# A six-layer local-attention transformer in two slots: the second slot's projections begin 40 rounds after the first's, where they began 4 rounds after

## The chip, the core and the metric

The kernel runs on one core of a Trainium2 chip. The metric is device time in microseconds (us) of one execution. Five engines take part, each with its own queue of instructions that it works off strictly in order, and they tell each other of finished work by semaphores: PE (TensorE, matrix products and transposes), ACT (ScalarE, functions and copies out of the accumulation banks), DVE (VectorE, elementwise and reductions), POOL (GpSimd, elementwise on the working memory) and SP (SyncE, which issues DMAs).

## What is computed

A float32 model of four layers. Each is `x = x + attention(layer_norm(x)) + ffn(layer_norm(x))`, on 8 sequences of 512 tokens with 128 features. In the second layer the "ffn" half is itself a transformer of six layers, and it is the part that the change touches:

```python
def attn_layer(x, Wqkv, qs, ksc, Wo):
    q, k, v = jnp.split(x @ Wqkv, 3, -1)          # 16 heads of 64
    q, k = l2norm(q) * qs, l2norm(k) * ksc
    q = q * cos * scale + rotate_half(q) * sin * scale
    k = k * cos * inv + rotate_half(k) * sin * inv
    out = local_attention(q, k, v)                # windows of 32, one window back
    return out @ Wo

def ffn_layer(x, g, bln, W1, b1, W2, b2):
    a, gate = jnp.split((layer_norm(x) * g + bln) @ W1 + b1, 2, -1)
    return a * gelu(gate) @ W2 + b2

for i in range(6):
    x = attn_layer(shift_tokens(x), ...) + x
    x = ffn_layer(shift_tokens(x), ...) + x
```

(shortened; `shift_tokens` moves half of the features by one token.) The other layers hold a windowed attention, two state-space scans, a mixture of experts and an attention across heads; the change leaves them alone.

## The kernel before, in words

`l1_transformer` (from L880) computes the six-layer transformer. Its two **slots** work on different sequences: slot 0 on sequences 0, 2, 4, 6 and slot 1 on 1, 3, 5, 7, layer after layer, each with buffers and four accumulation banks of its own. A sequence has four **tiles** of 128 tokens. The work of a slot is cut into small steps, and each step of a tile touches one engine, or two or three:

- **front** of a tile (`fronts`, from L919): `proj 0` and `proj 1` (PE: queries and keys), `square` (ACT: squares and a copy), `norms` (DVE: sums of squares), `root` (DVE: 13 small operations, a reciprocal square root), `scale` (DVE, L1307), `rotate` (POOL two products, L1267, beside DVE one product, L1313), `turn` (PE: 16 transposing matmuls in pairs, L1100), `q_ev` and `k_ev` (ACT), `v_mm` and `v_ev` (PE and ACT, values, twice).
- **back** of a tile (`backs`, from L955): `scores` (PE), `lower` (DVE: maximum and subtraction, L1316, L1318), `exp` (ACT, L1241), `p_turn` (PE, and DVE's sum L1322), `p_ev` (ACT, L1245), `sum` (PE), `norm` (DVE, L1330), `o_turn` (PE), `o_ev` (ACT), `out` (PE), `x_add` (DVE, L1335).
- after the fourth tile the **FFN** of the sequence: `f_mm`, `f_ev`, `f_turn`, `f_norm` (DVE: layer norm with a root, L1340 to L1349), `n_turn`, `n_ev`, then three times `hid` (PE), `gate` (ACT, GELU, L1255) and `hmul` (DVE, L1358), and `f_out` (PE) and `f_add` (DVE, L1361).

The order of all steps is made before any instruction is issued. The four generators of L996, `backs(0)`, `fronts(0)`, `backs(1)`, `fronts(1)`, are asked in turn, one step each; one such turn is a **round**. The steps land in the list `order`, and every engine's queue is that list with the steps that it has a part in. The only conditions are on the list: a back waits for its front, a front may be one tile ahead (`scored`), and the values' buffer must be free (`v_free`), which it is after `sum`, and for the fourth tile only after `f_out`, since the FFN uses it. `late` lets `OFFSET` rounds pass before the first step of `fronts(1)`.

A tile takes 14 rounds, an FFN 16, a sequence 72. Counted on the list, slot 0's FFNs begin (`f_mm`) at rounds 70, 142, 214 and so on, and slot 1's at 74, 146, 218, to 1730. The whole list has 1746 rounds. Semaphore counts are taken from the list, so the order on each engine is fixed by it.

The loads of tables by ACT (`ACT_TABLE_LOAD`) are put in by the build where a function follows one of another table: exp at L1241 and GELU at L1255 are such a pair.

Of the kernel before, what the change touches and what calls it, by code (L numbers as in the profile page):

```python
# [879 lines left out]
def l1_transformer(c, ins, xn):  # L880
# [3 lines left out]
    with ExitStack() as ctx:  # L884
# [34 lines left out]
        def fronts(s):  # L919
            st = state[s]  # L920
            for l in range(DEPTH):
                while l not in loads:
                    yield
                if ("fold", l) not in order:
                    order.append(("fold", l))
                for b in range(s, NB, 2):
                    order.append(("shift_mm", (l, b)))
                    yield
                    order.append(("shift_ev", (l, b)))
                    yield  # L930
                    for t in range(TPS):
                        it = (l, b, t)
                        for names in ([("proj", 0)], [("square", 0)], [("proj", 1)], [("square", 1), ("norms", 0)], [("norms", 1), "root", ("scale", 0)],
                                      [("rotate", 0)], [("scale", 1), ("turn", 0)]):
                            order.extend((name, it) for name in names)
                            yield
                        while st["scored"] < st["fronts"]:
                            yield
                        order.extend((("q_ev", it), (("rotate", 1), it)))
                        yield  # L940
                        order.append((("turn", 1), it))
                        yield
                        order.append(("k_ev", it))
                        yield
                        while not st["v_free"]:
                            yield
                        for v in range(2):
                            order.append((("v_mm", v), it))
                            yield
                            order.append((("v_ev", v), it))  # L950
                            yield
                        st["v_free"] = False
                        st["fronts"] += 1

        def backs(s):  # L955
            st, tile = state[s], 0
            for l in range(DEPTH):
                entered[l] += 1
                if entered[l] == 2 and l + 1 < DEPTH:
                    loads.append(l + 1)  # L960
                for b in range(s, NB, 2):
                    for t in range(TPS):
                        it = (l, b, t)
                        while st["fronts"] == tile:
                            yield
                        tile += 1
                        order.append(("scores", it))
                        st["scored"] += 1
                        yield
                        for name in ("lower", "exp", "p_turn", "p_ev", "sum"):  # L970
                            order.append((name, it))
                            if name == "sum" and t < TPS - 1:
                                st["v_free"] = True
                            yield
                        for name in ("norm", "o_turn", "o_ev", "out"):
                            order.append((name, it))
                            yield
                        order.append(("x_add", it))
                    for name in ("f_mm", "f_ev", "f_turn", "f_norm", "n_turn", "n_ev"):
                        order.append((name, (l, b)))  # L980
                        yield
                    for j in range(3):
                        for name in ("hid", "gate", "hmul"):
                            order.append(((name, j), (l, b)))
                            yield
                    order.append(("f_out", (l, b)))
                    st["v_free"] = True
                    yield
                    order.append(("f_add", (l, b)))

        def late(steps, n):
            for _ in range(n):
                yield
            yield from steps

        units = [backs(0), fronts(0), backs(1), late(fronts(1), OFFSET)]  # L996
        while units:
# [370 lines left out]
        c.barrier()  # L1368


OFFSET = 4


def layer1(c, ins, x):
# [916 lines left out]
```

## Time and profile before

| | |
|---|---|
| time, median of 3 runs | 12674.28 us (12662.69 to 12681.07) |
| profiled execution, its own time | 12664.25 us |
| its span, first to last instruction | 12663.0 us |
| the transformer in it | from about 2040 to 7492 us |
| mean granted TensorE clock | 0.886 |
| PE, DVE, ACT, POOL busy | 80%, 69%, 38%, 32% of the span |

A row of the timeline gives the start, the time taken, engine, line, operation, what is written and read, and in brackets how long the engine was idle ahead of it and who ended that. A row of the windows gives a stretch, its length, and each engine's busy time with its count of instructions, then the granted clock. "issue" is idle time for which the profile shows no releaser.

### The profile page before, as it was taken

Reading aid. Unit: us, or ns where it says so; the run is one execution under the profiler, and the core shown is the slowest. Engines: PE = TensorE matmul, PEld = TensorE weight load, DVE = VectorE, ACT = ScalarE, POOL = GpSimd, SP = SyncE. Lnnn points to the kernel's source line nnn. Section 1 sums busy time; section 2 is a strip of 40 time slices with the busy share of each in tenths; the row PEclk is TensorE's granted clock in tenths of the full one; section 3 lists DMA queues with packets and bytes.
Section 4 is the critical chain, followed back from the end, with each engine's and each line's share of the span. In section 5 each row is a group of like instructions: output and inputs, shape, how many; then the busy total and the mean of one; then the engine's idle time right before and its main releaser. Section 6 shows DMA issues by size and latency. Waiting matters only on the chain. (4 is left out here: it accounts for less than half of the span.)

```text
span 12663.0 us, 246383 instructions
## 1 busy us (share of the span) xinstructions
PE 10112.9 (80%) x108631; PEld 6924.6 (55%) x108631; DVE 8679.3 (69%) x12407; ACT 4856.9 (38%) x9045; POOL 4113.7 (32%) x1555
## 2 busy tenths in 40 slices
PE   5655877888888888888888858888888888799856
PEld 4432324555555555555555536777777777444324
DVE  4577777566565666656666549999999999533343
ACT  4422233444444444444444434444444444211211
POOL 0000001222222222222222218888888888100000
PEclk8866888999999999999999979999999999899967
DMA  0000000000000000000000000000000000100000
GB/s 8 1 2 3 0 0 20 2 2 11 2 2 10 2 2 10 2 2 11 2 2 2 2 8 1 1 1 1 1 1 1 1 1 1 21 1 1 3 2 7
DMA packets 44669, 48.41 MB, mean 4 GB/s; under 512 B 16059, under 2 KB 40009, under 8 KB 42828
## 3 DMA queue, kind: packets, MB, share of 16 engines
q1 hardware_dynamic: 43596, 32.64, 1.0%
q8 instruction: 852, 13.96, 0.5%
q14 instruction: 221, 1.81, 0.0%
HBM read 30.51 MB, written 2.10 MB: 3 GB/s over the span
## 5 line engine op out<-in xcount | busy, mean ns | idle before, releaser
L1582 POOL TENSOR_TENSOR E<-K,X 128x2048 f32<-128x2048 f32 (+9 forms) x768 | 2722.6, 3576 | 673.9 <-DVE EV L1615 346.0
L1267 POOL TENSOR_TENSOR B<-raw,rot 128x512 f32<-128x512 f32 x768 | 1386.8, 1833 | 4032.0 <-DVE raw L1307 4032.0
L1566 ACT ACTIVATE E<-E 128x512 f32<-128x512 f32 (+63 forms) x4096 | 1355.8, 408 | 1681.0 <-DVE E L1606 1681.0
L1505 PE MATMUL ps<-ident,E 128*128 128x128 f32 (+15 forms) x10240 | 1374.1, 290 | 449.8 <-ACT E L1566 448.2
L108 PE MATMUL ps<-qkv,xsT 128*64 128x512 f32 (+1 forms) x4608 | 1573.4, 637 | 152.7 <-ACT V L1237 124.7
L1505 PEld LDWEIGHTS ps<-ident,E 128*128 128x128 f32 (+15 forms) x10240 | 1180.6, 138 | 553.1 <-ACT E L1566 510.9
L1606 DVE TENSOR_TENSOR E<-E,ps 128x2048 f32<-128x2048 f32 (+9 forms) x768 | 1315.6, 1713 | 6.5 <-POOL E L1582 6.5
L1615 DVE TENSOR_TENSOR EV<-E,ps 128x2048 f32<-128x2048 f32 (+9 forms) x768 | 1305.7, 1700 | 0.4 <-PE ps L1505 0.3
L1505 PE MATMUL ps<-ident,EV 128*128 128x128 f32 (+15 forms) x10240 | 1292.0, 279 | 0.0
L1505 PEld LDWEIGHTS ps<-ident,EV 128*128 128x128 f32 (+15 forms) x10240 | 1147.8, 134 | 31.4
L1100 PE MATMUL ps<-ident,A 128*128 128x128 f32 x3072 | 851.0, 312 | 325.5 <-issue 304.5
L113 PE MATMUL ps<-ident,E 128*128 128x128 f32 x4160 | 640.7, 306 | 401.7 <-DVE E L424 197.3
L108 PEld LDWEIGHTS ps<-qkv,xsT 128*64 128x64 f32 (+1 forms) x4608 | 473.8, 163 | 793.5 <-issue 547.8
L113 PEld LDWEIGHTS ps<-ident,E 128*128 128x128 f32 x4160 | 533.9, 157 | 651.4 <-DVE E L424 222.0
L1100 PE MATMUL ps<-ident,B 128*128 128x128 f32 x3072 | 841.2, 309 | 0.0
L1100 PEld LDWEIGHTS ps<-ident,A 128*128 128x128 f32 x3072 | 499.1, 162 | 362.2 <-issue 357.2
L1307 DVE TENSOR_TENSOR raw<-raw,inv 128x1024 f32<-128x1024 f32 x384 | 649.0, 1690 | 17.7 <-DVE inv L867 0.4
L1237 ACT ACTIVATE V<-ps 128x1024 f32<-128x1024 f32 x384 | 393.8, 1025 | 687.1 <-PE ps L108 687.0
L1224 ACT ACTIVATE qT<-ps 128x1024 f32<-128x1024 f32 x192 | 196.8, 1025 | 1097.0 <-PE ps L1100 1097.0
L1864 DVE TENSOR_TENSOR h<-g,ps 128x512 f32<-128x512 f32 x256 | 176.1, 688 | 619.9 <-ACT g L1854 619.9
L1313 DVE TENSOR_TENSOR A<-raw,rot 128x1024 f32<-128x1024 f32 x384 | 538.6, 1403 | 6.1 <-issue 0.2
L1294 DVE TENSOR_REDUCE ss<-B 128x16 f32<-128x1024 f32 x384 | 457.1, 1191 | 102.7 <-ACT B L1218 102.7
(394 smaller groups left out, 16131.2 us busy)
## 6 DMA issues: line engine op xcount, KB each, us to landing
qkv<-in_L_ffn_Wqkv SPq DMA_DIRECT2D x6, 1536.0 KB
wo<-in_L_ffn_Wo SPq DMA_DIRECT2D x6, 512.0 KB
wo<-in_L_attn_Wo SPq DMA_DIRECT2D x128, 4.0 KB
wd<-in_L_ffn_w_down SPq DMA_DIRECT2D x2, 1024.0 KB, 17.1
out<-x SPq DMA_DIRECT2D x1, 2048.0 KB
w<-in_L_ffn_W SPq DMA_DIRECT2D x6, 341.0 KB
taps<-in_L_attn_conv_w SPq DMA_DIRECT2D x2, 512.0 KB
w<-in_L_ffn_W SPq DMA_DIRECT2D x12, 64.0 KB
```

What stands on the lines that cost most here:

```text
L108: return c.pe.matmul(out, lhsT, rhs, start=start, stop=stop, skip_group_check=True)
L113: return c.pe.transpose(out, in_, c.ident[0:k, 0:k])
L1100: i = e.matmul(c.ps[:, bk + h // 4, (h % 4) * P:(h % 4 + 1) * P], sl[term][:, j, 2 * h:2 * h + 2, :].rearrange("p a d -> p (a d)"), c.iden ...
L1267: i_ = e.tensor_tensor(sl["B"][:, j, :, o:o + 32], sl["raw"][:, j, :, i:i + 32], w["rot"][:, 2 + j, t, o:o + 32].unsqueeze(1).to_broadcast ...
L1294: e.tensor_reduce(ss[:, j, :], B[:, j, :, :], AX.X, ALU.add).then_inc(own.up())
L1307: e.tensor_tensor(raw[:, j, :, :], raw[:, j, :, :], inv[:, j, :].unsqueeze(2).to_broadcast([P, HEADS, HD]), ALU.mult).then_inc(unit)
L1313: e.tensor_tensor(A[:, j, :, :], raw[:, j, :, :], w["rot"][:, j, t, :].unsqueeze(1).to_broadcast([P, HEADS, HD]), ALU.mult).then_inc(cosines)
L1505: i = c.pe.matmul(c.ps[0:r, sl["bank"] + bank, q:q + P], by_key(buf, nk, n)[:, k, q:q + r], c.ident[:, :], start=k0 + k == 0 and q == 0, s ...
L1566: i = e.activation(E[:, k, 0:seen(k0 + k)], E[:, k, 0:seen(k0 + k)], ACT.Exp)
L1582: e.tensor_tensor(E, keys.unsqueeze(2).to_broadcast(shape), bound.unsqueeze(1).to_broadcast(shape), ALU.subtract).then_inc(differences)
L1606: e.tensor_tensor(E, E, c.ps[:, sl["bank"] + Q_BANK, 0:n].unsqueeze(1).to_broadcast([P, nk, n]), ALU.mult).then_inc(scaled)
L1615: e.tensor_tensor(by_query(Vs[it % VB], nk, n), by_query(Es[it % EB], nk, n), values.unsqueeze(2).to_broadcast([P, nk, n // HH, HH]), ALU. ...
```

## The change

```diff
-OFFSET = 4
+OFFSET = 40
 ...
         units = [backs(0), fronts(0), backs(1), late(fronts(1), OFFSET)]
```

Nothing else differs: the same steps are issued, each with the same instructions, apart from the table loads. Counted on the list, it has now 1782 rounds; slot 0's FFNs still begin at 70, 142, 214, and slot 1's at 110, 182, 254, to 1766. What stands side by side in a round is other work.

ACT's queue around one FFN, before: slot 0's and slot 1's FFN of the sequences 4 and 5 of a layer (L1255 is `gate`, L1241 `exp`, L1218 and L1219 `square`, L1237 `v_ev`, L1248 `n_ev`):

```order
L1248 ACTIVATE E<-ps,gb 128x512
L1210 ACTIVATE fT<-ps 64x512
L1211 ACTIVATE fT<-ps 64x511
L1255 ACT_TABLE_LOAD
L1255 ACTIVATE PT<-ps,b_1 128x512
L1248 ACTIVATE E<-ps,gb 128x512
L1255 ACTIVATE PT<-ps,b_1 128x512 x2
L1255 ACTIVATE PT<-ps,b_1 85x512
L1255 ACTIVATE PT<-ps,b_1 128x512
L1237 ACTIVATE V<-ps 128x1024
L1255 ACTIVATE PT<-ps,b_1 85x512
```

The six gates of the two slots follow one another behind one table load. The same queue now, around an FFN of slot 1, beside a tile of slot 0:

```order
L1255 ACT_TABLE_LOAD
L1255 ACTIVATE PT<-ps,b_1 128x512
L1218 ACTIVATE B<-ps 128x1024
L1219 ACTIVATE raw<-ps 128x1024
L1241 ACT_TABLE_LOAD
L1241 ACTIVATE E<-E 128x1024
L1218 ACTIVATE B<-ps 128x1024
L1219 ACTIVATE raw<-ps 128x1024
L1255 ACT_TABLE_LOAD
L1255 ACTIVATE PT<-ps,b_1 128x512
L1245 ACTIVATE PT<-ps 128x1024
L1255 ACTIVATE PT<-ps,b_1 85x512
```

The other slot's `square` and `exp` stand between the gates, and the second gate has a table load of its own. In all, ACT has 71 loads at L1255 and 70 at L1241, where it had 24 and 23.

DVE's queue now, from the first `hmul` (L1358) of such an FFN of slot 1, beside slot 0's tile (L1294 is `norms`, L1299 the first operation of `root`):

```order
L1358 SCALAR_TENSOR_TENSOR V<-ps,b_1,PT 128x512
L1316 TENSOR_REDUCE m<-ps 128x16
L1318 TENSOR_TENSOR E<-ps,m 128x2x8x64
L1294 TENSOR_REDUCE ss<-B 128x16
L1322 TENSOR_REDUCE den<-E 128x16
L1324 RECIPROCAL den<-den 128x16
L1294 TENSOR_REDUCE ss<-B 128x16
L1299 TENSOR_SCALAR ss<-ss 128x32
```

and before, in the same place of the queue:

```order
L1358 SCALAR_TENSOR_TENSOR V<-ps,b_1,PT 128x512 x3
L1358 SCALAR_TENSOR_TENSOR V<-ps,b_1,PT 85x512
L1358 SCALAR_TENSOR_TENSOR V<-ps,b_1,PT 128x512
L1361 TENSOR_TENSOR xn<-xn,ps 128x512
L1358 SCALAR_TENSOR_TENSOR V<-ps,b_1,PT 85x512
L1361 TENSOR_TENSOR xn<-xn,ps 128x512
```

Before, one `hmul` followed the other on DVE. Now a whole `lower`, two `norms`, the sum of exponentials, `root` (12 operations more behind the last row shown) and `scale` of the other slot stand between two of them.

## Rows read from the trace of the kernel before

**Rows 1.** The page, busy time of the engines
```profile
PE 10112.9 (80%) x108631; PEld 6924.6 (55%) x108631; DVE 8679.3 (69%) x12407; ACT 4856.9 (38%) x9045; POOL 4113.7 (32%) x1555
```
**Rows 2.** `f_add` (DVE, L1361): count, duration min/median/max in ns, first and last start
```profile
L1361 DVE TENSOR_TENSOR xn<-xn,ps x48: 686/689/690, 2286.6 to 7491.0; 128x512 f32<-128x512 f32 x48
```
**Rows 3.** Windows: 72 rounds, three tiles of them, the other 30 rounds
```profile
2788.00:3015.00 227.00, 187.75 (x3144) 127.60 (x3144) 144.95 (x266) 98.20 (x106) 57.71 (x33) 0.92 0.05 14
2788.00:2928.60 140.60, 117.84 (x2268) 83.20 (x2268) 94.49 (x156) 65.29 (x69) 40.23 (x24) 0.94 0.01 2
2928.60:3015.00 86.40, 69.91 (x876) 44.41 (x876) 50.46 (x112) 32.91 (x37) 17.47 (x10) 0.90 0.11 33
```
**Rows 4.** Groups by line, 2000 to 7500 us: busy us, mean ns; idle before, releaser
```profile
L1267 POOL TENSOR_TENSOR B<-raw,rot 128x512 f32<-128x512 f32 x768 | 1386.8, 1833 | 4032.0 <-DVE raw L1307 4032.0
L1100 PE MATMUL ps<-ident,A 128*128 128x128 f32 x3072 | 851.0, 312 | 325.5 <-issue 304.5 <-POOL B L1267 20.1
...
L113 PE MATMUL ps<-ident,E 128*128 128x128 f32 x3264 | 464.9, 287 | 204.4 <-DVE E L1349 167.5 <-DVE E L1330 34.9 <-ACT E L1241 1.8
...
L113 PE MATMUL ps<-ident,xn 128*128 128x128 f32 x384 | 60.6, 282 | 64.5 <-DVE xn L1335 39.4 <-DMA qs<-in_L_ffn_k_scale 25.1
...
L1255 ACT ACT_TABLE_LOAD x24 | 30.8, 1283 | 0.4
```
**Rows 5.** Timeline, the wait of `turn 0` for POOL in a tile
```profile
2834.26 5.66 POOL L1267 TENSOR_TENSOR B<-raw,rot 128x512 f32<-128x512 f32 x3
...
2836.59 0.45 PE L1100 MATMUL ps<-ident,A 128*128 128x128 f32 x1 [3.10 <-issue]
...
2842.89 0.27 PE L1100 MATMUL ps<-ident,A 128*128 128x128 f32 x1
```
**Rows 6.** Timeline, PE and ACT of a tile: `out`, `v_mm`, `scores`, `proj`, `square`
```profile
2846.36 1.95 PE L108 MATMUL ps<-wo,PT 128*128 128x128 f32 x16
...
2848.23 1.94 PE L108 MATMUL ps<-qkv,xsT 128*64 128x512 f32 x8
...
2850.10 0.61 PE L108 MATMUL ps<-l1mask,ident_bf 128*128 128x512 bf16 x2
...
2852.36 3.85 PE L108 MATMUL ps<-qkv,xsT 128*128 128x512 f32 x12
...
2856.85 1.02 ACT L1219 ACTIVATE raw<-ps 128x1024 f32<-128x1024 f32 x1
...
2858.83 1.98 PE L108 MATMUL ps<-qkv,xsT 128*128 128x512 f32 x4 [1.60 <-ACT V L1237]
```
**Rows 7.** Timeline, DVE of a tile: `lower`, `norms`, sum, `norms`, `root`, `scale`, `rotate`
```profile
2852.46 1.23 DVE L1316 TENSOR_REDUCE m<-ps 128x16 f32<-128x1024 f32 x1 [3.84 <-PE ps L108]
...
2856.07 1.22 DVE L1322 TENSOR_REDUCE den<-E 128x16 f32<-128x1024 f32 x1
...
2858.69 0.18 DVE L1299 TENSOR_SCALAR ss<-ss 128x32 f32<-128x32 f32 x1
...
2861.52 1.23 DVE L1307 TENSOR_TENSOR raw<-raw,inv 128x1024 f32<-128x1024 f32 x1
2862.78 1.23 DVE L1313 TENSOR_TENSOR A<-raw,rot 128x1024 f32<-128x1024 f32 x1
```
**Rows 8.** Timeline of an FFN: table load, `f_norm`, `n_turn`, `gate`, `hmul`, `hid`, `f_out`
```profile
2943.03 1.28 ACT L1255 ACT_TABLE_LOAD   x1
...
2946.13 0.89 DVE L1340 BATCH_NORM_STATS2 st<-ps 128x6 f32<-128x128 f32 x4 [5.54 <-PE ps L113]
...
2951.35 1.11 PE L113 MATMUL ps<-ident,E 128*128 128x128 f32 x4 [5.26 <-DVE E L1349]
...
2957.76 0.69 ACT L1255 ACTIVATE PT<-ps,b 128x512 f32<-128x512 f32 x1 [1.16 <-PE ps L108]
...
2958.48 0.75 DVE L1358 SCALAR_TENSOR_TENSOR V<-ps,b,PT 128x512 f32<-128x512 f32 x1 [1.09 <-ACT PT L1255]
2959.28 0.30 PEld L108 LDWEIGHTS ps<-E,w 128*128 128x128 f32 x2 [0.71 <-DVE V L1358]
...
2961.10 0.83 PE L108 MATMUL ps<-w,V 128*128 128x128 f32 x6
...
2966.11 1.94 PE L108 MATMUL ps<-qkv,xsT 128*64 128x512 f32 x8
```

## The prediction, made before the changed kernel ran

> **What bounds the kernel now.** The page says PE 80%, DVE 69%, ACT 38%, POOL 32% [rows 1]: no engine is full, and PE is the fullest. The change works in the transformer alone, so I leave the page there and first look for its beat. Slot 0's `f_add` comes first at 2286.6 us, and the last of slot 1, 23 sequences later, at 7491.0 [rows 2]: 5204.4 / 23 = 226 us for the 72 rounds of a sequence pair. The windows cut one such period: 227.0 us, of which three tiles (42 rounds) take 140.6, 3.35 a round, and the 30 rounds with the FFNs 86.4 [rows 3]. PE is busy for 84% of the tiles and 81% of the rest. So the FFN stretch, which looks like the serial part, is nearly as well filled as the attention: PE waits 39 us in a period, 23 in the tiles and 16 in the rest.
>
> What does PE wait for? The groups by line [rows 4]: 325.5 us ahead of `turn` (L1100), whose releaser is mostly not shown, but which starts as POOL's products end [rows 5]; 167.5 for the FFN's `f_norm` (L1349); 39.4 for `x_add`. The first is a chain: `square 1`, then on DVE `norms`, `root`, `scale`, then POOL two products of 1.83 us, then `turn 0`. It is 2.0 + 1.2 + 2.8 + 1.2 + 2 x 1.83 = 10.9 us long, and PE has only the other slot's steps to lay beside it. The program is bound by two chains that take turns in four in-order queues; **what counts is what stands between the links of a chain in each queue.**
>
> **What the change moves.** It removes and adds no arithmetic and no DMA: SP's queue and the weights' waits stay. Three things move.
>
> Prices first. PE at its high level, from the distances of starts: `out` 1.87, `v_mm` 1.87, `scores` 2.26, `proj` 1.72 [rows 6]; a `turn` of 16 matmuls 1.75, from 0.11 between starts. ACT: `square` with its copy 2.0, any other copy 1.0. DVE: `lower` 2.5, a `norms` 1.2, the sum 1.5, `root` 2.83 (2858.69 to 2861.52), `scale` 1.23 [rows 7], 1.7 in the mean beside POOL. FFN: `f_norm` 5.1 (2946.13 to 2951.2), `gate` 0.69, `hmul` 0.75, `f_out` 5.1 (2961.0 to 2966.1) [rows 8].
>
> *How I cost an order.* I walk the four queues round by round on paper: a step begins when its engine is free and its inputs are there, 0.1 us after. As a control I walked the order of before. It gives 45.5 us for a tile's 14 rounds (trace 46.9, a third of 140.6) and 81.9 for the other 30 (trace 86.4): 218.4 for the period against 227.0, 4% short, since I let PE run at its high clock throughout. The error is small and should be much the same on both sides, so I use differences.
>
> *The FFN beside a tile* (2 x 16 rounds of the 72). This is where the gain should be, and it is small. Take slot 1's FFN beside slot 0's tile. Time zero is the end of a `turn 0` of slot 0. `f_mm` runs at 3.6, `f_norm` 7.2 to 12.3, `n_turn` after it (PE idle 1.5, where before it waited 5.26 [rows 8]: a gain), `hid 0` 14.7, `gate 0` behind its table load at 17.1, `hmul 0` to 18.6, `hid 1` to 23.8. Now ACT's order is exp, square, gate: `exp` waits for the other slot's `lower` (20.5 to 23.0), `square 1` ends at 26.0, and `gate 1`, ready at 23.9, runs behind a second table load at 27.3 to 28.0. On DVE `hmul 1` stands behind `norms`, `root` and `scale`, which end at 30.95, so it ends at 31.7. PE had done the other slot's `p_turn` at 25.0 and has `hid 2` next: **it idles 6.8 us**, and `sum` and `turn 0` of the other slot stand behind `hid 2`. Stretch: 44.2 us. Slot 0's FFN beside slot 1's tile: `f_norm` now stands ahead of the other slot's `lower` on DVE, `exp` (13.0) ahead of `square 1` on ACT, so `scale 0` ends only at 21.0, POOL at 24.8, and `turn 0` waits 4.9 us. Stretch: 45.2 us.
>
> *Both in attention, slot 1 ahead by 4* (24 rounds). 40 rounds behind is, past an FFN, 32 ahead, and 32 = 2 x 14 + 4. Thirteen rounds of it walk to 43.7 us, the same beat as before within 2 us. But as a sequence begins, its `shift` puts slot 1's front 2 rounds later, and for one tile the fronts are 2 rounds apart, not 4: slot 0's `norms`, `root` come in DVE's queue ahead of slot 1's `scale 1`, and `turn` of both slots wait in turn for one POOL. These 11 rounds walk to 45.1 us, where 11 mean rounds of before walk to 33.4, and with their heavier PE work (32 us of it) perhaps 36.
>
> *Both in attention, slot 1 ahead by 2* (16 rounds, 40 = 3 x 14 - 2): backs 2 rounds apart, with slot 0's `shift` fronts at 4: 54.5 us.
>
> Sum: 43.7 + 45.1 + 44.2 + 54.5 + 45.2 = 232.7 on paper against 218.4: **+14.3 us a period.** Both slots are under way in rounds 40 to 1742, 1702 / 72 = 23.6 periods: +338 us.
>
> *The ends.* 36 rounds at the start now hold slot 0 alone, and 36 at the end slot 1 alone. One slot by itself takes its own chain, some 35 us for a tile's 14 rounds: 80 us at the start; at the end ten rounds with a front (25), ten of a last back (16), an FFN (26): 67. Against that the rounds with both shrink from 1738 to 1702, 36 x 3.15 = 113 us. Net +34. Bounds: 36 rounds more at the paired beat are +113; with PE never waiting alone it would be -20.
>
> *Table loads.* 94 more by the build's order, at 1.283 us [rows 4]: 121 us of ACT, which is 38% busy. Those I walked through are partly hidden (the load runs while the function waits for its input, as at 2943.03 [rows 8]) and stand in the sum. If none were hidden, +121; if all, 0; I add nothing. ScalarE: Activation LUTs, in the Trainium skill ("What ACT_TABLE_LOAD costs"), puts a switch at about 2.66 us, the load of 1283 ns and a drain of 1380. By that rule 94 switches would be 250 us of ACT and the upper end 130 us higher. The trace agrees on the load; of a drain ahead of it nothing is seen, the idle time before all 24 loads is 0.4 us in sum.
>
> Total: 338 + 34 = +372 on the profiled execution's own 12664.25, which stands 10 us below the median of 12674.28 and inside the runs. I forecast 13036 us.
>
> **The rivals.** *(a) It overlaps as meant: faster.* The place is the FFN: its waits for `f_norm` and `x_add` (167.5 + 39.4 us [rows 4]) go under the other slot's tile, and the tiles keep their beat. Gain 207, ends +34: 12491 us. It decides if DVE's work of the other slot does not come between `hmul j` and `hid j+1`, less than about 1.5 us per link. For it speaks the low DVE busy time of the FFN; against it that DVE, where the FFNs stand together, is free for exactly this chain, and that the order printed above now has lower, norms, root and scale in the middle of it. *(b) Levelling.* If only PE's fill counts, the whole period goes at the tiles' 84%: PE's 187.75 busy us [rows 3] / 0.838 = 224.0, -3 a period, -71, and +34 for the ends: 12627, and with the ends at their bound 12706. So this case straddles no change. *(c) Half.* The lags of 2 cost less than walked, as `root` and POOL leave room: half of +14.3, 169 + 34: 12867. *(d) Worse.* The walk's 4% is not the same on both sides: PE's longer idle times, 5 to 8 us, drop it to 1.2 GHz oftener. After a wait of 3.1 us the matmuls of a `turn` take 0.45 instead of 0.27 us [rows 5] and the 16 lose 1.7. With one more such loss a tile pair, 96 x 1.7 = 163, and half of the loads in the way, 60: 13259. *(e) It does not do what it says.* "Half a sequence" would be 36 of the 72 rounds, and 40 is no multiple of the 14 of a tile; the list has slot 1's FFNs at 110, 182, 254 between slot 0's at 70, 142, 214, so that part is done, but the lag inside a tile isn't chosen. That is in the sum.
>
> **The numbers.** Forecast 0.62 (its own range 12880 to 13180), (c) 0.12, (d) 0.12, (a) 0.08, (b) 0.06. A measurement of this kernel can tell some 0.2%, 25 us, from no change. All of forecast, (c), (d) and a third of (b) are slower: 0.87, rounded; faster (a) and a third of (b): 0.10; the same 0.03. The range from 12760 to 13260 leaves out (a), (b) and the outer parts of (c) and (d), about 2 in 10.
>
> **What would show it.** The windows of a period should give 240 us where they gave 227, DVE and PE busy times as before, so a lower share; the groups by line more idle time ahead of `turn` (325.5 to over 500 us) and less for L1349 (167.5 to under 80); a wait of about 7 us of PE for an L1358 (`hmul 1`) in every second FFN; 71 and 70 table loads; the granted clock in the transformer not above 0.92. I am wrong if the period is under 227 us, if the `hmul` wait isn't there, or if the stretches with an FFN beside a tile take less than 40 us for 16 rounds.

## The result, and the profile after

The changed kernel takes 13173.72 us (median of 4 runs, 13171.71 to 13185.61) against 12672.02 (4 runs): a ratio of 1.0398, 95% interval 1.038 to 1.0416. It is 502 us slower, where 372 were forecast. Its profiled execution has a span of 13172.5 us, 509.5 more than before.

The period first. The rows of `f_add` after the change answer to [rows 2]:

```profile
L1361 DVE TENSOR_TENSOR xn<-xn,ps x48: 686/687/689, 2276.9 to 8002.0; 128x512 f32<-128x512 f32 x48
```

Slot 0's 24 `f_add`s end from 2277.6 to 7919.3 us: 23 periods of 245.3 us. In the trace of before they end from 2287.2 to 7483.1, 225.9 us each. That is +19.4 a period and +446 in all; the first ends 10 us earlier and slot 1's last comes 83 us behind slot 0's, where it came 9 behind: the ends make +65, and 446 + 65 = 511, which is the growth from 2000 us to the last `f_add`.

The windows of the changed kernel, the whole transformer and one period cut at slot 0's last `x_add`, its `f_add`, slot 1's last `x_add`, its `f_add`, and slot 0's next last `x_add` (16, 24, 16 and 16 rounds; columns as in [rows 3]):

```profile
2000.00:8002.70 6002.70, 4700.22 (x75493) 3197.65 (x75491) 3419.03 (x6251) 2490.86 (x2637) 1343.33 (x774) 0.87 0.02 5
2471.30:2520.10 48.80, 39.16 (x460) 24.59 (x459) 23.61 (x54) 17.97 (x20) 7.93 (x4) 0.90 0.01 2
2520.10:2614.50 94.40, 72.02 (x1448) 51.67 (x1445) 62.50 (x99) 40.16 (x42) 26.92 (x15) 0.87 0.01 2
2614.50:2660.40 45.90, 37.68 (x474) 24.97 (x474) 23.64 (x54) 21.47 (x23) 7.77 (x6) 0.89 0.01 1
2660.40:2714.30 53.90, 43.42 (x771) 30.20 (x768) 31.74 (x51) 24.29 (x25) 12.99 (x8) 0.91 0.01 2
```

The same stretch of the kernel before:

```profile
2000.00:7491.70 5491.70, 4504.21 (x75462) 3013.93 (x75460) 3434.50 (x6248) 2356.16 (x2543) 1388.52 (x774) 0.92 0.02 5
```

The 511 us are in two parts. PE is **busy** 196 us longer (4504 to 4700) with the same matmuls, at a granted clock of 0.87 instead of 0.92: more of its work ran at 1.2 and less at 2.4 GHz. And it **waits** 315 us longer: 5491.7 - 4504.2 = 987.5, 6002.7 - 4700.2 = 1302.5. Which waits, the groups by line say (2000 to 8000 us, against [rows 4]):

```profile
L1100 PE MATMUL ps<-ident,A 128*128 128x128 f32 x3072 | 941.2, 335 | 637.3 <-issue 608.6 <-POOL B L1267 18.8 <-ACT qT L1224 9.8
...
L113 PE MATMUL ps<-ident,E 128*128 128x128 f32 x3264 | 494.2, 301 | 352.4 <-DVE E L1330 191.1 <-ACT E L1241 95.7 <-DVE E L1349 64.4
...
L108 PE MATMUL ps<-E,w 128*128 128x512 f32 (+1 forms) x576 | 386.3, 807 | 157.6 <-DVE V L1358 140.1 <-ACT E L1248 17.4
L108 PE MATMUL ps<-kT,qT 64*32 64x64 f32 (+1 forms) x30720 | 352.8, 215 | 55.2 <-issue 55.2
L108 PE MATMUL ps<-V,PT 64*32 64x64 f32 x24576 | 318.1, 247 | 9.1 <-ACT PT L1245 5.5 <-issue 3.2
...
L1255 ACT ACT_TABLE_LOAD x71 | 91.1, 1283 | 1.3
L1241 ACT ACT_TABLE_LOAD x70 | 89.8, 1283 | 1.3
```

One row of before that [rows 4] does not have, `sum`, with idle time ahead of it for which no releaser is shown:

```profile
L108 PE MATMUL ps<-V,PT 64*32 64x64 f32 x24576 | 319.6, 231 | 192.8 <-issue 192.8
```

The wait for the FFN's layer norm (L1349) shrank from 167.5 to 64.4 us, which is what an FFN beside a tile can give. The wait of `turn` (L1100) nearly doubled from 325.5 to 637.3, `o_turn` waits 191 us for `norm` (L1330), where it waited 35, `p_turn` 96 for `exp` (L1241), where it waited 2, and the FFN's `hid` 140 for `hmul` (L1358), where no such wait is listed. Against that stand three gains: the idle time inside `sum` went from 192.8 to 9.1 us, that of the projections (`proj` and `v_mm`, mostly behind `v_ev`) from 152.7 to 60.3, and that behind `x_add` from 39.4 to 0.4. So `turn` and `sum` together went from 518 to 646 us: the doubling of `turn` alone overstates the loss.

The last of these is the wait that was walked on paper. DVE of the changed kernel in slot 1's FFN beside a tile of slot 0, and then PE:

```profile
2884.13 1.22 DVE L1316 TENSOR_REDUCE m<-ps 128x16 f32<-128x1024 f32 x1 [4.30 <-PE ps L108]
...
2890.36 0.18 DVE L1299 TENSOR_SCALAR ss<-ss 128x32 f32<-128x32 f32 x1
...
2893.18 1.22 DVE L1307 TENSOR_TENSOR raw<-raw,inv 128x1024 f32<-128x1024 f32 x1
2894.32 0.74 DVE L1358 SCALAR_TENSOR_TENSOR V<-ps,b,PT 128x512 f32<-128x512 f32 x1
```
```profile
2889.25 1.04 PE L113 MATMUL ps<-ident,E 128*128 128x128 f32 x8
2895.12 3.30 PE L108 MATMUL ps<-E,w 128*85 128x512 f32 x4 [4.83 <-DVE V L1358]
```

Its gate was done at 2891.53, but on DVE `root` and `scale` of slot 0 stand ahead of `hmul 1`; it starts at 2894.32, and PE, which has `hid 2` next, idles 4.83 us. This wait is there in all 24 FFNs of slot 1, 5.8 us in the mean and 6.27 in most, and in none of slot 0. The four matmuls of `hid 2` behind it take 3.6 us in the mean, where those of slot 0's `hid 2`, without a wait, take 1.95: the wait is paid a second time by the low clock.

The longest waits of PE lie in the 24 rounds between the FFNs. All of them over 0.7 us in the window 2520.1 to 2614.5:

```profile
2540.98 0.45 PE L1100 MATMUL ps<-ident,A 128*128 128x128 f32 x1 [3.29 <-issue]
2556.99 0.45 PE L1100 MATMUL ps<-ident,A 128*128 128x128 f32 x1 [7.70 <-issue]
2596.07 1.97 PE L113 MATMUL ps<-ident,E 128*128 128x128 f32 x8 [5.29 <-DVE E L1330]
2608.50 0.45 PE L1100 MATMUL ps<-ident,A 128*128 128x128 f32 x1 [5.42 <-issue]
```

Four waits, 21.7 us, and behind each the matmuls start at the low clock (those of `turn` take 0.45 us, not 0.27, and the eight of `o_turn` 1.97, where they took 1.04 at 2889.25).

### The profile page after: what moved, and what is told of

It is laid out like the page before. It is cut to its first block and busy times, and to the rows that moved or that the text cites. A ratio compares the mean times of both kernels' runs of the same rounds, so it can differ in the third digit from the quotient of the medians.

```text
span 13172.5 us, 246477 instructions
## 1 busy us (share of the span) xinstructions
PE 10303.7 (78%) x108631; PEld 7105.8 (54%) x108631; DVE 8659.7 (66%) x12407; ACT 4990.4 (38%) x9139; POOL 4068.2 (31%) x1555
## 5 line engine op out<-in xcount | busy, mean ns | idle before, releaser
L1267 POOL TENSOR_TENSOR B<-raw,rot 128x512 f32<-128x512 f32 x768 | 1341.7, 1772 | 4590.7 <-DVE raw L1307 4590.7
L108 PE MATMUL ps<-qkv,xsT 128*64 128x512 f32 (+1 forms) x4608 | 1496.3, 614 | 60.3 <-ACT raw L1219 22.9
L1100 PE MATMUL ps<-ident,A 128*128 128x128 f32 x3072 | 941.2, 335 | 637.3 <-issue 608.6
L113 PE MATMUL ps<-ident,E 128*128 128x128 f32 x4160 | 671.2, 317 | 551.0 <-DVE E L424 198.6
L113 PEld LDWEIGHTS ps<-ident,E 128*128 128x128 f32 x4160 | 566.2, 165 | 742.5 <-DVE E L424 223.2
L1100 PE MATMUL ps<-ident,B 128*128 128x128 f32 x3072 | 931.2, 332 | 0.0
L1100 PEld LDWEIGHTS ps<-ident,A 128*128 128x128 f32 x3072 | 538.6, 175 | 671.4 <-issue 668.5
L1237 ACT ACTIVATE V<-ps 128x1024 f32<-128x1024 f32 x384 | 393.0, 1023 | 975.1 <-PE ps L108 975.1
L1316 DVE TENSOR_REDUCE m<-ps 128x16 f32<-128x1024 f32 x192 | 234.7, 1222 | 679.5 <-PE ps L108 679.5
L1307 DVE TENSOR_TENSOR raw<-raw,inv 128x1024 f32<-128x1024 f32 x384 | 616.3, 1610 | 17.7 <-DVE inv L867 0.4
L1313 DVE TENSOR_TENSOR A<-raw,rot 128x1024 f32<-128x1024 f32 x384 | 565.6, 1478 | 4.2
```

The source lines that it names most:

```text
L108: return c.pe.matmul(out, lhsT, rhs, start=start, stop=stop, skip_group_check=True)
L113: return c.pe.transpose(out, in_, c.ident[0:k, 0:k])
L1100: i = e.matmul(c.ps[:, bk + h // 4, (h % 4) * P:(h % 4 + 1) * P], sl[term][:, j, 2 * h:2 * h + 2, :].rearrange("p a d -> p (a d)"), c.iden ...
L1237: e.activation(V[:, v0:v0 + 2, :, :].rearrange("p w j d -> p (w j d)"), two, ACT.Copy).then_inc(v_ev)
L1267: i_ = e.tensor_tensor(sl["B"][:, j, :, o:o + 32], sl["raw"][:, j, :, i:i + 32], w["rot"][:, 2 + j, t, o:o + 32].unsqueeze(1).to_broadcast ...
L1307: e.tensor_tensor(raw[:, j, :, :], raw[:, j, :, :], inv[:, j, :].unsqueeze(2).to_broadcast([P, HEADS, HD]), ALU.mult).then_inc(unit)
```

## The experiments

Theory 1 was that the loss is in how the two slots' chains interlock inside a tile: their lag and who stands first. Its rival, theory 2, that it is the FFN beside a tile. Periods below are the ends of slot 0's first and last `f_add`, over 23.

**The lag alone.** OFFSET = 2: the FFNs stay together.

```diff
-OFFSET = 4
+OFFSET = 2
```

> OFFSET = 2: the FFNs of both slots still stand together, every tile of slot 1 is 2 rounds behind slot 0's. Theory 1 (it is the lag of the two slots inside a tile that costs: root, scale and POOL's products of both land in the queues together): far slower than before, a tile pair takes some 53 us where it took 47, 96 pairs, so about 13250 us (13000 to 13450). Theory 2 (it is the FFN beside a tile that costs): within 50 us of before, 12670.

Measured: 12990.81 us, ratio 1.0242 (1.0227 to 1.0258), period 238.9. The lag alone costs 311 us, so theory 2 cannot be the whole. But it is 13.0 us for four tile pairs, 3.3 a pair and not 6: just under theory 1's range. Nor does a lag of 2 cost the same everywhere: the 16 rounds of the change with a lag of 2 take 54.1 us (mean of 23), where 16 mean rounds of before are 53.6.

**Half a period.** `OFFSET = 36`, the lag 8 on both sides of an FFN.

> OFFSET = 36, exactly half of the 72 rounds: FFNs stand beside tiles as with 40, but the lag inside a tile is 8 on one side of an FFN and 8 on the other (6 where a sequence's shift has moved the front), never 2. Theory 1: the 24 rounds that took 96 us with 40 fall to about 81 and the period to 230, so about 12820 us (12700 to 12900). Theory 2: as with 40, 13050 to 13200 us.

Measured: 13021.22 us, ratio 1.0263 (1.0244 to 1.0281), period 239.2. It lies between the two ranges: 6 us a period better than 40, 13 worse than 4. I had taken for granted that a lag of 8 costs nothing; run e10 asks that.

**The FFN beside a tile, at the lag of before.** The list is made 70 rounds a sequence, five times 14, so that both sides of an FFN can have a lag of 4 with slot 0 leading. Two `yield`s go in `fronts`, which puts `proj 0` into the round of `shift_mm` and `shift_ev` too, and two in `backs`:

```diff
                     order.append(("shift_mm", (l, b)))
-                    yield
                     order.append(("shift_ev", (l, b)))
-                    yield
...
-                    for name in ("f_mm", "f_ev", "f_turn", "f_norm", "n_turn", "n_ev"):
-                        order.append((name, (l, b)))
+                    for names in (("f_mm", "f_ev"), ("f_turn",), ("f_norm",), ("n_turn", "n_ev")):
+                        order.extend((name, (l, b)) for name in names)
                         yield
```

> Control for the next: shift_mm and shift_ev in one round, f_mm and f_ev in one, n_turn and n_ev in one, so a sequence takes 70 rounds, five times 14, and OFFSET = 4. Same instructions. Both theories: near before, 12600 to 12760 us.

> The same 70 rounds with OFFSET = 32: the FFNs stand beside the other slot's tiles, and slot 1 is 4 rounds behind slot 0 in every tile on both sides of an FFN, in front and back. Only the place of the FFNs and the 28 single-slot rounds at either end differ from the control. Theory 1: about 90 us over the control (50 for the ends, 2 us a period for the FFN beside a tile), 50 to 160. Theory 2: 300 to 450 us over it.

Measured: the control 12894.84 us, ratio 1.0165 (1.0149 to 1.0181), period 235.0; with OFFSET = 32 13160.83 us, ratio 1.0377 (1.0359 to 1.0394), period 244.8. The control missed its range: these merged rounds, with not one instruction changed, cost 215 us. That alone says how much hangs on the interlock. The trace gives the place: of the 9.1 us that its period is longer, 8.6 lie between slot 0's third `x_add` and slot 1's last (57.2 to 65.9 us, means of 23), where the next sequence's `shift` and first front stand beside the last tile; the FFNs' own merged rounds cost next to nothing. The pair differs by 266 us, between the theories: the ends, and 9.8 us a period. The windows of the two transformers, first the control, then OFFSET = 32:

```profile
2000.00:7718.30 5718.30, 4565.06 (x75491) 3073.99 (x75489) 3480.06 (x6251) 2352.87 (x2543) 1431.36 (x774) 0.92 0.02 5
```
```profile
2000.00:7978.70 5978.70, 4741.68 (x75496) 3188.48 (x75494) 3432.51 (x6252) 2495.85 (x2639) 1450.09 (x774) 0.88 0.02 5
```

Of the 260 us, the ends included, 177 are PE's busy time and only 84 its waits. PE does the same matmuls, at a granted clock of 0.88 instead of 0.92: what the FFN beside a tile costs at this lag is mostly clock.

**The table loads.** The gate's GELU becomes Identity, another function, once with OFFSET = 4 and once with 40:

```diff
-c.ps[0:n, bb + 1, :], ACT.Gelu, bias
+c.ps[0:n, bb + 1, :], ACT.Identity, bias
```

> OFFSET = 4, with Identity in place of GELU in the FFN's gate, so the gates need no table of their own and ACT loads none in the transformer but one; the gate's value is another function. It is the control of the next run. Both theories: 12600 to 12670 us, 0 to 70 under before, since 47 loads go and most of them lay beside other work.

> OFFSET = 40, with Identity in place of GELU; the 94 additional table loads of the change are gone and all else of its order stays. Theory 'loads hidden': it stays 440 to 500 us above its control, as the change is above before (502). Theory 'loads in the way': 94 x 1.283 = 121 us of the difference go and it is 360 to 400 above its control.

Measured: 12683.08 us, ratio 0.9999 (0.999 to 1.0009), and 13144.69, ratio 1.0371 (1.0353 to 1.0388): 462 us apart, where the change is 502. With OFFSET = 4, the 47 loads cost nothing that can be measured (the expectation had the time 13 us too low). With 40 the additional 94 cost 40 us, with an uncertainty of some 30, of the 121 that ACT spends on them: mostly hidden, as the prediction had it. The 250 us from the figure of the Trainium skill (ScalarE: Activation LUTs, "What ACT_TABLE_LOAD costs") do not show: idle time ahead of all 141 loads is 2.6 us in sum (1.3 in each of the two rows above). Where the function's input is there already, the changed kernel shows the whole switch, 1.3 us from one function to the next:

```profile
2888.51 1.02 ACT L1219 ACTIVATE raw<-ps 128x1024 f32<-128x1024 f32 x1
2889.55 1.28 ACT L1255 ACT_TABLE_LOAD   x1
2890.84 0.69 ACT L1255 ACTIVATE PT<-ps,b 128x512 f32<-128x512 f32 x1
```

**The clock.** Eight bf16 matmuls that nothing needs, ahead of `turn 0`'s wait:

```diff
                     else:
                         e.wait_ge(raw_there, nth["square", it + (1,)])
+                        for _ in range(8):
+                            mm(c, c.ps[:, bk, :], c.ident_bf[:, :], mask[:, :].unsqueeze(1).to_broadcast([P, PAIRS, WK]))
+                    e.wait_ge(cosines, nth["rotate", it + (j,)])
+                    e.wait_ge(sines, nth["rotate", it + (j,)])
```

(the last two waits stood ahead of the `if` before.)

> OFFSET = 4, with 8 bf16 matmuls of 512 columns (some 0.22 us each) put ahead of turn 0's wait for rotate, into the bank that turn 0 then overwrites; they add work that nothing needs, 192 x 1.8 = 340 us of PE. Control of the next. Theory 'PE's low clock follows its waits for turn': part of the added work falls into the waits and the rest is partly paid back by faster matmuls: 0 to 150 us above before. Theory 'the clock does not depend on these waits': 150 to 340 above.

> OFFSET = 40 with the same 8 matmuls ahead of turn 0's wait. The change's 637 us of waits for turn are nearly twice those of before, and PE's busy time rose by 194 us with the same work. Theory 'the low clock follows the waits': the mean of turn's matmuls falls from 335 towards 300 ns, and the time is 13020 to 13180, not above the change. Theory 'the clock does not depend on them': 335 ns stay and the time is 13250 or more.

Measured: with OFFSET = 4 12635.44 us, ratio 0.9962 (0.9947 to 0.9977), **faster** than before, though PE does 1536 more matmuls, and below the ranges of both theories; with 40 13114.14 us, ratio 1.0341 (1.0326 to 1.0356), 60 under the change. `turn` in the two (OFFSET = 4, then 40; it is L1102 there):

```profile
L1102 PE MATMUL ps<-ident,A 128*128 128x128 f32 x3072 | 703.3, 276 | 107.4 <-POOL B L1269 107.4
```
```profile
L1102 PE MATMUL ps<-ident,A 128*128 128x128 f32 x3072 | 762.9, 291 | 373.9 <-POOL B L1269 355.8 <-issue 11.5 <-ACT qT L1226 6.7
```

Its matmuls fell from 312 to 276 ns and from 335 to 291 in the mean; the granted clock of the transformer rose from 0.92 to 0.96 and from 0.87 to 0.92. So the low clock does follow the waits for `turn`. With PE's wait filled, the releaser shows as well: POOL's `rotate`, which stood as "issue" before.

**Who stands first in a round.** Same OFFSET = 40, same rounds:

```diff
-        units = [backs(0), fronts(0), backs(1), late(fronts(1), OFFSET)]
+        units = [backs(1), late(fronts(1), OFFSET), backs(0), fronts(0)]
```

> OFFSET = 40, but slot 1's generators are asked ahead of slot 0's in each round, so that in the stretches where slot 1 leads by 2 or 4 rounds its steps also stand first inside a round (its scale 1 ahead of slot 0's root, for one). Same rounds, same FFNs beside the same tiles. Theory 1 (the order inside a round makes part of the 16 us of the 24 rounds after slot 0's FFN): the period falls from 245.3 to 238 to 243, 13000 to 13120 us. Theory 2 (only the rounds between the slots count): within 30 us of the change, 13174.

Measured: 12916.34 us, ratio 1.0188 (1.0173 to 1.0203), period 234.7: 257 us under the change, more than expected. The gain is where theory 1 puts it. The stretch from slot 0's `f_add` to slot 1's last `x_add`, mean of 23, fell from 96.4 to 83.4 us; the other three changed by +1.6, +1.3 and -0.6. One such window of this run:

```profile
2509.40:2592.70 83.30, 66.54 (x1379) 46.54 (x1378) 60.61 (x98) 37.73 (x40) 24.33 (x15) 0.92 0.01 2
```

What the turned order does on PE can be read from the traces. Where the slot that is behind has `sum` and `turn 0`, the leading slot has `out` and `v_mm 0` in the same round of the list, 1.87 us each [rows 6]. In the change they stand behind `turn 0` and wait with it; this is the longest wait of the window above:

```profile
2547.81 1.49 PE L108 MATMUL ps<-V,PT 64*32 64x64 f32 x128
2556.99 0.45 PE L1100 MATMUL ps<-ident,A 128*128 128x128 f32 x1 [7.70 <-issue]
...
2560.43 2.26 PE L108 MATMUL ps<-wo,PT 128*128 128x128 f32 x16
2562.61 1.94 PE L108 MATMUL ps<-qkv,xsT 128*64 128x512 f32 x8
```

Turned around, they run ahead of it and fill most of that wait:

```profile
2536.36 1.95 PE L108 MATMUL ps<-wo,PT 128*128 128x128 f32 x16
2538.24 1.94 PE L108 MATMUL ps<-qkv,xsT 128*64 128x512 f32 x8
2540.11 1.49 PE L108 MATMUL ps<-V,PT 64*32 64x64 f32 x128
2544.69 0.45 PE L1100 MATMUL ps<-ident,A 128*128 128x128 f32 x1 [3.10 <-issue]
```

In the whole trace of the change, 46 waits of `turn` over 5 us have an `out` behind them, 312 us in sum; before and in this run there is none. That `out` and `v_mm 0` are what matters, and not the order on DVE that turned with them, is read and not tested by itself.

**The same turned around.** The swap with OFFSET = 4, so that the slot that is behind stands first:

> OFFSET = 4 as before, but slot 1's generators are asked first in each round, so the slot that is 4 rounds behind stands first inside a round, in all four tiles of a sequence. Theory 1 (the slot that leads has to stand first, whatever the lag: that is why the swap took 10.6 us off the period with OFFSET = 40): the period rises from 225.9 to 233 to 245, 12850 to 13110 us. Theory 2 (the swap helped only where the fronts of both slots were 2 rounds apart, the 11 rounds as slot 1 begins a sequence): within 60 us of before.

Measured: 12919.15 us, ratio 1.0183 (1.0166 to 1.02), period 236.3, theory 1. `turn` waits 755.7 us where it waited 325.5 [rows 4]:

```profile
L1100 PE MATMUL ps<-ident,A 128*128 128x128 f32 x3072 | 881.9, 320 | 755.7 <-issue 741.5 <-POOL B L1267 7.5 <-DVE A L1313 5.4
```

The waits over 5 us with an `out` behind them are here too, 72 of them, 539 us in sum. And the beat is that of the change: from slot 1's `x_add` to slot 0's and on to slot 1's next, 14 rounds, 43.4 + 8.5 = 51.9 us, where the first 14 of the change's 24 rounds take 44.1 + 8.5 = 52.6, those of run e9 46.2. In the kernel before, the same 14 rounds as those taken from e12 are 48.3 us. So of these two slots, the one that leads by 4 rounds has to stand first inside a round as well. That it costs 10.4 us a period here and 10.6 with OFFSET = 40 is in part chance: here more rounds have the wrong order and cost 17.5 us, and the 20 from slot 0's last `x_add` to slot 1's `f_add` give 7.1 back.

**The lag of 8 by itself.** `OFFSET = 8`.

> OFFSET = 8: the same lag of 8 rounds inside a tile as OFFSET = 36, with the FFNs 8 rounds apart, so half of one beside half of the other. If the FFN beside a tile costs what run e4 less e3 says (9.8 us a period), the period is 229 to 232 where OFFSET = 36 has 239.2, 12740 to 12820 us. If the loss of OFFSET = 36 is the lag of 8 itself, it is 236 to 239 and 12900 to 12980 us.

Measured: 12994.0 us, ratio 1.025 (1.0236 to 1.0264), period 238.7, against 239.2 with OFFSET = 36. The period lies in the second range, the time 14 us above it. So the loss of OFFSET = 36 is there without its FFNs moved apart by half a sequence, which adds 0.6 us. Not all of it is the lag inside tiles, since with OFFSET = 8 half of each FFN stands beside the other slot's tile already: of its some 13 us a period over before, 7 lie in the 42 rounds without an FFN, from slot 0's first `x_add` of a sequence to its last (149.0 against 141.6 us), and 6 in the 30 rounds with the FFNs (90.3 against 84.4). At a lag of 4, moving the FFNs from together to wholly beside tiles cost 9.8 (e4 less e3): that price depends on the lag.

**A version that beats both.** OFFSET = 4 with the filling matmuls also ahead of `n_turn`'s wait for `f_norm`.

> A version meant to beat both kernels: OFFSET = 4 with the 8 filling matmuls ahead of turn 0's wait (12635 with these alone) and 8 more ahead of n_turn's wait for f_norm, where PE waits 167 us in sum for L1349. 48 x 1.8 = 86 us of added work falls into these waits. If the clock that follows is worth as much as at turn: 12580 to 12625. If the FFN's matmuls already run fast behind that wait: 12630 to 12670, no gain over the first fill.

Measured: 12624.56 us (5 runs), ratio 0.9958 (0.9944 to 0.9972), 55 us under the kernel before. The wait for `f_norm` fell from 167.5 to 85.5 us and the FFN's `hid` matmuls from 712 to 676 ns, but from the first fill alone (0.9962) it can't be told.

## Why the prediction came out as it did

The sign, the waits that were named and the mechanism (a link of one chain behind a long piece of the other) were right, and the time came inside the range. But the loss is 502 us where 372 were forecast: two terms of the sum were too small, and one step of the method failed. That the waits came out somewhat too high took back a part of the missing clock, which is luck.

By place, the 19.4 us of a period lie so: the 24 rounds with slot 1 ahead by 4 take 96.4 us, where 24 mean rounds of a tile before are 80.4, +16.0; the 16 with slot 1 ahead by 2, 54.1 against 53.6, +0.5; the two FFN stretches, 94.9 against the 92.0 that are left of before's period, +2.9.

- *The FFN beside a tile*: walked 44.2 us for slot 1's FFN and 45.2 for slot 0's, measured 46.2 and 48.7 (means of 23). The gain at `f_norm`, the second table load and the wait behind `root` are all in the trace; the wait is 5.8 us in the mean, where 6.8 were walked.
- *Both in attention, slot 1 ahead by 4*: walked 43.7 + 45.1 = 88.8 us for 24 rounds, measured 96.4, the largest miss. It named DVE's order as the cause for the 11 rounds of the shifted fronts, but took the 13 rounds ahead of them for "the same beat as before within 2 us". The trace has 52.6 us for the first 14 of the 24 rounds and 43.7 for the other 10, where the walk has some 47.8 and 41.0 (an eleventh of 45.1 moved to the first part). So most of the miss is in the part that was taken for unchanged. Run e9 takes 6.5 us off either part: a lead of 4 with the wrong slot first is expensive by itself.
- *Slot 1 ahead by 2*: walked 54.5, measured 54.1.
- *The step that failed*: "the error is small and should be much the same on both sides". The walk let PE run at its high clock, so all of its 372 us were waits. Measured, PE waits 315 us longer and is busy 196 us longer: nothing stood in the sum for the clock. The rival "worse" had priced it at 163. Nor need the 4% of the control be the clock alone, as the prediction has it: `sum` idles 192.8 us in the kernel before, 8.0 a period, for which the walk has no price, and this idle time is gone in the changed kernel. How much of it made the period longer isn't shown, as `turn 0` often waits right behind it all the same. The walk came 8.6 us short in the period of before and 12.6 in that of after (232.7 to 245.3), so its error was not the same on both sides. That the total of the waits came near all the same is in part chance.
- *The ends*: +34 forecast, with the period's loss counted 23.6 times. Counted so, 19.4 x 23.6 = 458 of the 511, and the ends are +53; the +65 above go with 23 periods.
- *The table loads*: put at nothing on top of those walked; e6 allows some 40 us for all.
- *PE's busy time as before*, named as a sign, did not hold (+196 us); DVE's did (3434.50 and 3419.03).
- *Faster, as meant*: needed the FFN's waits to vanish and nothing to take their place. `f_norm`'s wait gave 103 us; `hmul`'s took 140.

How the 19.4 us of a period divide among causes is settled only in part: 10.6 go when the round's order is turned, which is shown; 8.7 stay with the leading slot first. The pair e3, e4 has 9.8 for the FFN beside a tile, but with 70 rounds and slot 0 leading throughout, and e2 and e10 show that this price depends on the lag: that the 8.7 are the same thing is not shown. Why the merged rounds cost 215 us (e3) stays open.

## What to carry to other kernels

Work of two independent streams that is laid side by side in in-order queues gains only if no link of one chain lands behind a long piece of the other: print the order, look at what stands between each producer and its consumer on every engine, and do so on both sides of each place where the streams' lag changes. A stream that leads should also be issued first inside a step; here that was worth 10 us of 245 a period where the lead was 4 of 14 rounds, and next to nothing where it was 2. And price a wait of PE by what follows it as well: the long waits shown here were followed by matmuls at half the clock, and filling waits with useless matmuls made the kernel 0.4% faster.

## What the runs showed of the hardware

- Of the change's 511 us, 196 are the same matmuls run slower; 1536 more matmuls shortened the kernel before by 48 us, since `turn`'s fell from 312 to 276 ns.
- In the kernel before, PE stands still in the middle of a `sum`, with all of its input there:

```profile
2865.12 1.21 PE L108 MATMUL ps<-V,PT 64*32 64x64 f32 x102 [1.89 <-issue]
2867.41 0.45 PE L1100 MATMUL ps<-ident,A 128*128 128x128 f32 x1 [1.08 <-issue]
```

  This happens where `sum` follows directly on the other slot's `scores`, after some 185 short matmuls in a row. Before has 96 such places and 96 pauses over 0.5 us ahead of a matmul of `sum`, 192.8 us in all; run e3 has 96 and 96, run e4 71 and 74, run e9 46 and 51. In the changed kernel a `proj` or more stands between the two every time: no such place, 6 pauses, and the group idles 9.1 us. The profile names no releaser, and the cause stays open.
